# Experts and combination run batch by batch inside the drain of the last batch, slot outputs kept on chip

### What is the reference?

```python
# attention, per batch b and head h
q, k = l2norm(heads(layernorm(x) * ln_w + ln_b @ Wq)), ...   # and Wk; v = heads(x @ Wv)
resonance = sigmoid((q @ k.T - THRESH) * SHARP)
collapse = (resonance * gate_q[:, None] * gate_k[None, :]) @ v
x = layernorm(x + collapse @ Wo + bo)                         # x1
# soft experts, per batch
xn = layernorm(x) * gamma + beta
logits = einsum('bnd,des->bnes', l2norm(xn) * scale, l2norm(mu))
dispatch = softmax(logits, axis=1)            # over the 16 experts as written
combine = softmax(logits.reshape(B, N, E * S), axis=-1)
slot_in = einsum('bnd,bnes->besd', xn, dispatch)
h = gelu(einsum('besd,edh->besh', slot_in, w1) + b1)
slot_out = einsum('besh,ehd->besd', h, w2) + b2
out = layernorm(x + einsum('besd,bnes->bnd', slot_out, combine))
```

### What was edited?

The slots of the drain, from s = 64 on, get an additional end stage number n = s - 66 on every engine, and after slot 74 the end stages go on alone to n = 18. End stage n computes the slot outputs of batch n (TensorE, then a float16 high part on ScalarE and a low part on VectorE), the combination and the residual of batch n - 1, and the final norm and the store of batch n - 2. The output layer now makes its result with slots on partitions, in one PSUM bank for one batch: four expert pairs stand in column groups of 32, and the hidden values have zeros in the rows of the other expert of a pair (GpSimd clears these buffers in slot 62). So slot outputs don't go to DRAM, and b2 is added by a small matmul instead of a 128-partition broadcast. The hidden layers are computed for batches 0 to 12 in slots 64 and 65 and for batches 13 to 15 behind slot 74. The weights are loaded in slot 61, and x1 and combine weights come into a ring of four places: batches 0 to 3 in slots 64 and 65, batch s - 64 in slot s from 68 on. Output stores have four buffers instead of two.

```diff
-            return score_ps[c % 2][:, 0, 0:D] if c >= WO_TAIL else b0[:, 0:D]
+            return score_ps[1][:, 0, 0:D] if c >= WO_TAIL and c % 2 == 0 else b0[:, 0:D]
...
+        FIRST_GROUP = 13
+        RING = 4
+        groups = [(0, FIRST_GROUP), (FIRST_GROUP, B)]
...
-        b2_all = res_flat[:, 0:E * D].rearrange("p (e d) -> p e d", e=E)
-        slot_out = res_flat[:, E * D:E * D + 4 * M * D].bitcast(F16).rearrange("p (r m a d) -> p r m a d", r=4, m=M, a=2)
...
+        w1s = stack_even[:, 0:KC * E * HF].rearrange("p (k e h) -> p k e h", k=KC, e=E)
+        w2s = stack_even[:, KC * E * HF:KC * E * HF + EP * D].rearrange("p (a d) -> p a d", a=EP)
...
+        hidden_flat = [hl_flat[:, 0:4 * HID], xs_flat[:, 0:2 * HID], v_flat[:, 0:2 * HID]]
...
+        spots = [stack_odd[:, 0:2 * TD], stack_odd[:, 2 * TD:4 * TD], res_flat[:, 4 * TD:6 * TD], res_flat[:, 6 * TD:8 * TD]]
...
+        out_sb = res_flat[:, 0:4 * TD].rearrange("p (a t d) -> p a t d", a=4, t=TC)
+        y2 = vpad_flat[:, 0:2 * TD].rearrange("p (a t d) -> p a t d", a=2, t=TC)
+        so_parts = vpad_flat[:, 2 * TD:3 * TD].bitcast(F16).rearrange("p (r k c d) -> p r k c d", r=2, k=KC, c=2)
...
+        h_ps = [[f0, score_ps[0][:, 1, :]], [f1, coll_ps]]
+        comb_ps = [score_ps[0][:, 0, :], score_ps[0][:, 1, :]]
+
+        def last_steps(slot_step):
+
+            return range(slot_step(LAST) + 1, B + 3)
+
+        def end_step(s):
+            return s - (NCH + 2)
...
-                    sp.wait_ge(pv_done, 4 * NCH)
-                    sp.wait_ge(gate_ready, 2 * B)
+                    sp.wait_ge(sc_ready, 8 * TC * (B - 1))
+                    sp.wait_ge(gate_ready, 2 * (B - 1))
...
-                    sp.dma_start(b2_all, b2.unsqueeze(0).broadcast_to([P, E, D])).then_inc(b2_loaded, 16)
-
+                    sp.wait_ge(qn_ready, NCH)
+                    for i in range(2):
+                        sp.dma_start(qk[16 * i:16 * i + 16, 0, 0:D], b2).then_inc(b2_loaded, 16)
+
+                def load_batch(b):
+
+                    if b < 2:
+                        sp.wait_ge(sc_ready, 8 * NCH)
+                        sp.wait_ge(gate_ready, 2 * B)
+                    elif b < RING:
+                        sp.wait_ge(pv_done, 4 * NCH)
+                    else:
+                        sp.wait_ge(y2_step, TC * (b - RING + 1))
                     for k in range(2):
-                        sp.wait_ge(x1_stored[k], 16 * TC)
-                    sp.wait_ge(comb_stored, 16 * 2)
-                    load_batch(sp, None, 0)
-                    load_batch(sp, None, 1)
+                        sp.wait_ge(x1_stored[k], 16 * 2 * (b + 1))
+                    sp.dma_start(x1_in(b), x1_dram[b * T:(b + 1) * T, :].rearrange("(t p) d -> p t d", p=P)).then_inc(xc_loaded[b % RING], 16)
+                    sp.wait_ge(comb_stored, 16 * (b + 1))
+                    sp.dma_start(comb_in(b), comb_dram[b].rearrange("p (t a k n) -> p t a k n", t=TC, a=2, k=KC))\
+                        .then_inc(xc_loaded[b % RING], 16)
...
-                    if s == NCH + 2:
+                    if s == NCH - 3:
...
+                    if s == NCH:
+                        load_batch(0)
+                        load_batch(1)
+                    if s == NCH + 1:
+                        load_batch(2)
+                        load_batch(3)
+                    if s >= NCH + RING:
+                        load_batch(s - NCH)
...
+                for b in range(LAST - NCH + 1, B):
+                    load_batch(b)
...
+                    if s == NCH - 2:
+                        for k in range(TC):
+                            pool.wait_ge(stack_loaded[k], 16 * B)
+                        nc.gpsimd.memset(hidden_flat[0], 0.0).then_inc(hidden_zero, 1)
+                        pool.wait_ge(z_ready, NCH)
+                        nc.gpsimd.memset(hidden_flat[1], 0.0).then_inc(hidden_zero, 1)
+                        pool.wait_ge(v_gated, NCH)
+                        nc.gpsimd.memset(hidden_flat[2], 0.0).then_inc(hidden_zero, 1)
+                    if s >= NCH:
+                        end_stage(end_step(s))
...
+                def end_stage(n):
+                    if batch_ok(n - 1):
+                        out_stats(n - 1)
...
+                    if s == NCH:
+                        for a in range(EP // 2):
+                            hidden_gelu(0, a)
+                    if s == NCH + 1:
+                        for a in range(EP // 2, EP):
+                            hidden_gelu(0, a)
+                    if s >= NCH:
+                        end_stage(end_step(s))
+                    if s == LAST:
+                        for a in range(EP):
+                            hidden_gelu(1, a)
+
+                def hidden_gelu(g, a):
+                    if g == 0 and a == 0:
+                        act.wait_ge(expert_loaded, 16 * (KC + 4))
+                        act.wait_ge(hidden_zero, 3)
+                    b_from, b_to = groups[g]
+                    act.wait_ge(h_ready, EP * g + a + 1)
+                    for i in range(2):
+                        rows = slice(HF * i, HF * i + HF)
+                        nc.scalar.activation(hidden(a)[rows, b_from:b_to, i, :],
+                                             h_ps[g][a % 2][rows, 0:(b_to - b_from) * S].rearrange("p (b s) -> p b s", s=S),
+                                             ACT.Gelu, bias=b1_col[rows, a:a + 1]).then_inc(h_done, 1)
+
+                def slot_out_hi(b):
+                    act.wait_ge(so_ready, b + 1)
+                    if b >= 2:
+                        act.wait_ge(comb_ready_ps, 2 * (b - 1))
+                    nc.scalar.activation(so_parts[:, b % 2, :, 0, :], f0[:, :].rearrange("p (k d) -> p k d", k=KC), ACT.Copy,
+                                         scale=SO_SCALE).then_inc(so_hi, 1)
+
+                def normalise_out(b):
+                    act.wait_ge(ostat_ready, 3 * (b + 1))
+                    if b >= 4:
+                        act.wait_ge(out_stored[b % 4], 16 * (b // 4))
+                    for t in range(TC):
+                        nc.scalar.activation(out_sb[:, b % 4, t, :], y2[:, b % 2, t, :], ACT.Identity,
+                                             scale=orstd[:, b % 2, t:t + 1], bias=oshift[:, b % 2, 1, t:t + 1]).then_inc(out_ready, 1)
+                    act.wait_ge(out_ready, TC * (b + 1))
+                    act.dma_start(out_rows[b * T:(b + 1) * T, :].rearrange("(t p) d -> p t d", p=P),
+                                  out_sb[:, b % 4, :, :]).then_inc(out_stored[b % 4], 16)
+
+                def end_stage(n):
+                    if batch_ok(n):
+                        slot_out_hi(n)
+                    if batch_ok(n - 2):
+                        normalise_out(n - 2)
+
                 slots(act, slot, FIRST, LAST)
+                for n in last_steps(end_step):
+                    end_stage(n)
+                for k in range(4):
+                    act.wait_ge(out_stored[k], 16 * B // 4)
 
...
                     if c >= WO_TAIL:
-                        if c >= WO_TAIL + 2:
+                        if c == WO_TAIL + 1:
+                            pe.wait_ge(log_step, LOGITS_TAIL)
+                            pe.wait_ge(logT_copied, LOGT_TAIL)
+                        if c >= WO_TAIL + 1:
                             pe.wait_ge(y_step, 3 * (c - 2) + 1)
...
+                    if s == NCH:
+                        for a in range(EP // 2):
+                            hidden_layer(0, a)
+                    if s == NCH + 1:
+                        for a in range(EP // 2, EP):
+                            hidden_layer(0, a)
+                    if s >= NCH:
+                        end_stage(end_step(s))
+                    if s == LAST:
+                        for a in range(EP):
+                            hidden_layer(1, a)
+
+                def hidden_layer(g, a):
+                    b_from, b_to = groups[g]
+                    if a == 0:
+                        pe.wait_ge(slot_copied, b_to)
+                        if g == 0:
+                            pe.wait_ge(expert_loaded, 16 * (KC + 4))
+                            pe.wait_ge(v_shifted, NCH)
+                        else:
+                            pe.wait_ge(log_step, NCH)
+                    if a >= 2:
+                        pe.wait_ge(h_done, 2 * (EP * g + a - 1))
+                    for k in range(KC):
+                        for i in range(2):
+                            last = nc.tensor.matmul(h_ps[g][a % 2][HF * i:HF * i + HF, 0:(b_to - b_from) * S], w1s[:, k, 2 * a + i, :],
+                                                    slotT[:, k, 2 * a + i, b_from:b_to, :].rearrange("p b s -> p (b s)"),
+                                                    start=(k == 0), stop=(k == KC - 1), tile_position=(0, HF * i))
+                    last.then_inc(h_ready, 1)
+
+                def output_layer(b):
```

(125 more changed lines are left out.)

166 lines of the change are left out of this document (18 added, 148 removed).

### Where does the old version spend its time?

The page is one execution under the profiler, slowest core; times in us unless marked ns, Lnnn a source line. Parts: engine busy times, 40 slices in busy tenths (PEclk is TensorE's granted clock), DMA queues, the critical chain, the costliest instruction groups (busy, mean ns, idle before and its releaser), DMA issues. The chain is left out here.

```text
span 1096.9 us, 19936 instructions
## 1 busy us (share of the span) xinstructions
PE 860.4 (78%) x5652; PEld 352.1 (32%) x5652; DVE 804.8 (73%) x2465; ACT 715.5 (65%) x1016; POOL 724.0 (66%) x1080
## 2 busy tenths in 40 slices
PE   5579998889898888888888888888988972453853
PEld 2222332323232323333332333332323321332642
DVE  6766888878787778777878888877786553535776
ACT  0278779686868586868776778777778872033344
POOL 4997998787878687878777878787775322200232
PEclk9589999989899999999999999998999986587897
DMA  4444454555545455545553646463655429555896
GB/s 109 87 92 92 92 112 88 107 128 106 126 107 128 99 124 105 125 106 125 105 125 85 142 91 143 94 133 88 135 103 110 101 49 240 120 162 182 287 378 217
DMA packets 336802, 141.17 MB, mean 129 GB/s; under 512 B 280528, under 2 KB 332496, under 8 KB 336592
## 3 DMA queue, kind: packets, MB, share of 16 engines
q1 hardware_dynamic: 325936, 130.68, 51.8%
q10 hardware_dynamic: 10784, 9.58, 2.6%
HBM read 43.75 MB, written 29.36 MB: 67 GB/s over the span
## 5 line engine op out<-in xcount | busy, mean ns | idle before, releaser
L594 ACT ACTIVATE res<-score 128x1024 f32<-128x1024 f32 x512 | 490.3, 1028 | 135.5 <-PE score L717 134.9
L481 POOL TENSOR_TENSOR rn<-sums,minus_half 128x32 f32<-128x32 f32 x64 | 360.5, 5633 | 30.7 <-DVE sums L1061 30.7
L734 PE MATMUL coll_ps<-res,vpad 128*32 128x512 f32 x2048 | 272.3, 611 | 0.0
L717 PE MATMUL score<-stack 64*128 64x512 f16 x1024 | 178.4, 401 | 72.7 <-ACT res L594 71.6
L717 PEld LDWEIGHTS score<-stack 64*128 64x128 f16 x1024 | 38.6, 94 | 244.4 <-ACT res L594 194.4
L760 PE MATMUL f<-wqk_hi,zT 128*128 128x512 f16 x256 | 92.4, 403 | 0.0
L1419 POOL TENSOR_TENSOR orstd<-ovar,minus_half 128x4 f32<-128x4 f32 x16 | 16.5, 1033 | 112.3 <-DVE ovar L1464 102.4
L487 POOL TENSOR_TENSOR yvar<-ymv,ln_eps 128x1 f32<-128x1 f32 x64 | 14.8, 232 | 104.8 <-DVE ymv L1122 104.1
L760 PE MATMUL f<-wv_hi,zT 128*128 128x272 f16 x256 | 68.0, 326 | 19.4 <-DVE v_raw L1041 17.4
L1057 DVE TENSOR_REDUCE sums<-sqg 128x32 f32<-128x512 f32 x64 | 43.6, 681 | 49.9 <-ACT sqg L635 49.9
L481 POOL TENSOR_TENSOR xrn<-xss,minus_half 128x1 f32<-128x1 f32 x64 | 39.6, 618 | 58.8 <-DVE xss L1151 58.8
(11 more groups left out here) (198 smaller groups left out, 1716.9 us busy)
## 6 DMA issues: line engine op xcount, KB each, us to landing
xs<-in_L_attn_x_dram SPq DMA_DIRECT2D x64, 128.0 KB, 3.0
xr<-in_L_attn_x_dram SPq DMA_DIRECT2D x64, 128.0 KB, 2.3
x_scratch<-x SPq DMA_DIRECT2D x64, 128.0 KB, 2.1
combine_scratch<-combT SPq DMA_DIRECT2D x16, 512.0 KB, 3.5
out_dram<-res ACTq DMA_DIRECT2D x16, 512.0 KB, 6.0
slot_out_scratch<-res SPq DMA_DIRECT2D x32, 128.0 KB
coll<-slot_out_scratch SPq DMA_DIRECT2D x16, 256.0 KB, 7.7
logit<-x_scratch SPq DMA_DIRECT2D x6, 512.0 KB, 5.5
```

The costliest lines, as they stand in the source:

```text
L481: return nc.gpsimd.tensor_tensor(dst, src, minus_half[:, 0:n], ALU.pow)
L594: nc.scalar.activation(res[:, u, 2 * t:2 * t + 2, :], score_ps[t][:, :, :], ACT.Sigmoid, bias=-THRESH * SHARP, scale=SHARP).then_inc(sig_d ...
L717: last = nc.tensor.matmul(score_ps[t][:, odd, :], stack[rows, b % 2, 1, pair, k * P:(k + 1) * P], stack[rows, b % 2, 0, pair, :], start=Tr ...
L734: last = nc.tensor.matmul(coll_ps[32 * q:32 * q + 32, :], vpad[:, b % 2, k, pair, HD * odd:HD * odd + 2 * HD], res[:, 2 * (w // 2) + q // ...
```

### What were the times without the change?

| what | value |
|---|---|
| time, median of 3 runs | 1099.57 us (1097.27 to 1099.71) |
| the profiled execution's own time | 1098.98 us |
| its span in the profile | 1096.9 us |
| busy: PE, VectorE, ScalarE, GpSimd | 860.4, 804.8, 715.5, 724.0 us |
| HBM read, written | 43.75 MB, 29.36 MB |
| attention's last slots end | about 901 us |
| experts begin, first combination, end | 977.7, 1017.1, 1096.9 us |

### What did the forecast say?

With in-order engines, a drain slot was to cost its own chain plus an end stage: slot 66 at 924 us, 76 of slots to 1001, 8 of hidden layers, end stages to 1049, 10 to close: span 1059, time 1062 us, range 1046 to 1084.

### What happened to the run time?

Run time went down by 4.1%.

The changed kernel takes 1052.37 us (median of 4 runs, 1051.70 to 1056.29) against 1098.42 us (median of 4 runs of before): the ratio is 0.9585, with a 95% interval of 0.9567 to 0.9603. The profiled execution took 1052.65 us, its span is 1050.6 us.

A forecast was written before the change was run, and what follows sets the result against it.

The forecast's parts named there:

- Slot 66 starts at 924 us instead of 936: Ahead of the drain: without slot outputs' round trip and b2's 2 MB, slot 66 begins at about 924 us, 12 us gained.
- The drain's slots cost 8.5 us each with an end stage: In the drain: slots of 6 us become 8.5 with an end stage; nine take 76 us, batch 8's outputs ready at 1001.
- The danger: In the drain: transposes queue behind 1 MB loads, TensorE at half clock; slots 12 us, end stages 7, 1106 us; slower 0.05.
- Hidden layers of the last three batches, 8 us exposed: Behind the drain's slots: the hidden layers of the last three batches are not hidden and take 8 us.
- Eight more end stages at 5 us, and 10 us to close: Behind the last hidden layers: eight end stages at 5 us end at 1049 us; statistics, norm and last store add 10.
- 12 us from the wait, the rest from overlap: Whole gain: 12 us from slot 66's shorter wait, the rest from overlap, since the 39 us of experts mostly vanish.

### Why was the prediction right, and where its steps were off?

The prediction was 1062 us, with a range of 1046 to 1084, and 1052.4 us was measured: faster, as forecast, by 4.15% of the time before. No single cause made it; the largest is that experts and combination now run while the software pipeline drains, 19.0 us. A slot is one step of the pipeline, with one chunk of 128 rows in each of its stages; the drain is the stretch behind the attention, from slot 66, whose logits wait for a small transpose by DMA, to batch 15's slot inputs in slot 73. Taking the parts out one after the other on the chip, the 45.6 us (4.15% of 1099) divide so:

- 19.0 us: experts and combination run in the drain. With all end stages behind the drain the kernel took 1066.4 us (ratio 0.9708 instead of 0.9585, 13.5 us), with the hidden layers of 13 batches there too 1072.4 us (0.9758, another 5.5 us).
- 15.4 us: the rewritten experts and combination themselves, with slot outputs kept on chip and four output buffers instead of two. A kernel with the weights and b2's broadcast loaded as before and nothing overlapped took 1084.3 us (0.9860); its stretch behind the drain is 104.1 us, that of before 120.1 us.
- 11.2 us: what stands in the queue that SyncE issues into, ahead of slot 66's transpose. Leaving out b2's broadcast brought 0.41% (4.5 us), loading the weights in slot 61 instead of slot 66 0.61% (6.7 us), net of what it costs the attention.

These shares belong to this order of the steps; taken in another order they could be split otherwise.

The steps one by one:

*Slot 66 starts at 924 us instead of 936.* Measured 924.4. The wait there was on a queue: the chain's transposes stood behind everything that SyncE had issued before. The prediction set b2's 2 MB that go against 2 MB more of batch loads, which is no gain in bytes, and did not count the 2 MB of weights that leave slot 66; the 12 us had no working, and that they came out is in part luck. The runs give the weights the larger share. Counted from a transpose in slot 60, ahead of every difference, slot 66 starts 74.8 us later in the kernel with nothing overlapped, 81.3 us with the weights put back into slot 66 and 86.3 us with b2 as well. It also left out that the weights in slot 61 hold up the attention: from slot 60's transpose to slot 64's it takes 47.6 to 49.2 us in the four kernels that load them there, and 45.1 to 45.2 us in the others. The executions differ by up to some 5 us before slot 60 already, so a hit within half a microsecond says little.

*The drain's slots cost 8.5 us each with an end stage (slot outputs of one batch, combination of the one before, norm of the one before that), nine of them 76 us, batch 8's outputs at 1001 us.* This step made most of the 10 us by which the time was too high: batch 8's low part ended at 992.3 us, 67.9 us after slot 66's start. The base was mis-sized, not the addition. The prediction took 6 us per slot of the drain from 41.7 us, dividing by seven; from slot 66's logits to slot 73's slot inputs are eight slots, 5.1 us each (41.2 us in the kernel with its end stages moved out). It added 2.5 us per slot for the end stage; measured were (60.3 - 41.2) / 8 = 2.4 us. Behind the drain an end stage takes 4.6 us, so a slot of the drain hid about half of it.

*The danger: transposes behind batch loads in every slot and TensorE at its lower clock, slots of 12 us (1106 us).* It did not come. The slot input matmuls of batch 15 show it; first the full change, then the kernel with the end stages behind the drain, each a row of the timeline of TensorE:

```profile
981.75 2.79 PE L960 MATMUL f<-disp,xn_parts 128*128 128x256 f16 x24 [1.12 <-DMA disp<-disp_es]
```

```profile
963.08 4.80 PE L958 MATMUL f<-disp,xn_parts 128*128 128x256 f16 x24 [11.16 <-DMA disp<-disp_es]
```

The same kind of matmuls takes 4.80 us behind an idle time of 11.2 us, and 2.79 us in the change, where end stages keep TensorE busy; the granted clock over these rows is 1.00 in the change against 0.57, and over the whole stretch 0.81 against 0.63, where 0.5 and 1 are its two levels of 1.2 and 2.4 GHz. So the work that was added made the drain's own matmuls faster. "TensorE: Matmul & The Clock Gate" of the Trainium skill says in its section on what is actually happening that a clock gate ahead of the array runs it at half rate after idleness and at full rate when busy; the trace agrees. The other half of this danger was real: in the change, the slot inputs started 6.2 us after batch 15's dispatch transpose was issued, about 4 us behind the issue of a batch load; it was 4.4 us before, and also in the kernel whose loads come behind the drain. It was 1.7 us, not the several per slot that this danger supposed.

*Hidden layers of the last three batches, 8 us exposed.* From batch 8's outputs at 992.3 us to the end of these layers at 1002.5 us it took 10.2 us: ScalarE first finished the norm of batch 6, and the table load of 1.3 us came behind it.

*Eight more end stages at 5 us, and 10 us to close.* Measured 39.0 us to the end of batch 15's residual (1002.5 to 1041.5 us) against 40, with a steady 4.6 us per batch at the end, and 9.1 us to close.

*12 us from the wait, the rest from overlap.* Here the account was wrong. Overlap brought 19.0 us, and 15.4 us more came without any overlap, because the code behind the drain itself got shorter. The traces show in which way: in the kernel before the expert stage took 40.3 us ahead of 79.8 us of combination; without overlap the new one has 15.0 us of hidden layers ahead of 88.7 us of end stages. The end stages hold the output layer and the float16 parts of the slot outputs as well, and are only 8.9 us longer than the old combination. That one was held by its stores: of its 79.9 us, the chain that ended last spends 35.4 us in five output stores. The last two of them:

```profile
1062.91 7.77 DMA out_dram<-res
...
1072.95 6.67 DMA out_dram<-res
```

With two output buffers the norm of a batch waits for the store of the batch two before it. In the three kernels with nothing overlapped the stores take as long (medians 7.0 to 7.4 us), but with four buffers none is in the chain. What the two added buffers are worth alone was not run. An estimate from these rows: with two, a pair of batches would need a norm, an issue and a store, 2.1 + 0.4 + 7.0 to 7.4 us, so 9.5 to 9.9 us against the 9.3 us that it takes, and some 2 to 5 us for eight pairs.

With the stores of slot outputs cut to an eighth in the kernel before, it took 0.68% less, so 7.5 us went by bytes written to DRAM. The rest, the fixed times from issue to landing and VectorE's 21.2 us of adding b2 and making low parts for 16 experts, was not taken apart by a run; that VectorE's work is what holds the 33.8 us of expert stage that remain with small stores is only argued from its busy time.

### What carries over to other kernels?

A drain of a software pipeline has room, but an end stage put into in-order slots is neither free nor paid in full: run the pipeline with the added work moved out, and compare both stretches, here 19.1 us longer inside against 30.4 us shorter behind. Count what a queue holds ahead of a small transfer that the chain waits for; large loads that nobody needs yet are to be issued away from such a transfer, and the place they go to is to be checked too: here weights five slots earlier and one broadcast less brought 11 us, after the earlier load had cost the attention 2.5 to 4 us. Before a time in one trace is compared with that in another, take both from an event ahead of the edit. And when several ideas are in one change, take them out one after another: a sum that comes out right can have its parts wrong.

### What did the runs show of the hardware?

- Two issues of the experts' w1 on SyncE took 2.31 us in the kernel before, 3.07 us in slot 61 of the changed one, and 6.36 us where four batches of loads stood ahead of them. Issue time is not fixed; it was longest where most had been issued before. "DMA: Bandwidth & Descriptors" of the Trainium skill says, in its section on queues, rings and completion order, that each DMA engine consumes a ring's descriptors in ring order; the wait of the small transpose behind the loads (7.4 us in the change, from 917.0 to 924.4 us) agrees with it.
- Added work raised TensorE's granted clock from 0.63 to 0.81 in the drain's stretch.
- With 2.1 MB of weights issued in slot 61, the transpose of combine weights issued in the same slot held SyncE's sequencer for 4.3 to 4.4 us (four traces) instead of 2.0 to 2.1 us (the four others).
- Executions drift apart during the attention: the same transpose of slot 60 is issued at 847.2 to 852.8 us in eight traces, with nothing changed ahead of it in the queues. With b2's broadcast put back, slot 66 started 8.4 us later by the clock of the trace, and 4.0 us later counted from slot 64; the ratio of the times says 4.0 us.
